# Order of scatter, padding and expert loads between attention and experts of a fused attention and mixture-of-experts kernel

**Profiler page.** How to read it: one execution, slowest core, us unless ns; L and a number is a source line. 1 busy time by engine, 2 the same in 40 slices (tenths; PEclk the granted TensorE clock), 3 DMA queues, 4 the chain that set the end, 5 groups by cost and what they waited for, 6 DMA issues and landing times.

```text
span 1113.5 us, 31293 instructions
## 1 busy us (share of the span) xinstructions
PE 1009.6 (91%) x10616; PEld 841.8 (76%) x10617; DVE 704.8 (63%) x1780; ACT 446.6 (40%) x940; POOL 363.1 (33%) x377
## 2 busy tenths in 40 slices
PE   5799999999999999999999872499999999999985
PEld 4687777778777787777877551388888888888864
DVE  3402678878888888888888636356555555565543
ACT  2365454445554455544544340223323333233221
POOL 3300123324433244333433244024333333333322
PEclk9899999999999999999999875699999999999998
DMA  8598224331433224331343377464433333333321
GB/s 286 174 320 284 72 74 152 133 108 62 151 143 131 84 96 151 139 131 65 120 151 133 131 285 252 93 198 64 57 50 52 54 48 51 52 48 43 42 34 20
DMA packets 104521, 131.72 MB, mean 118 GB/s; under 512 B 56640, under 2 KB 93696, under 8 KB 96928
## 3 DMA queue, kind: packets, MB, share of 16 engines
q1 hardware_dynamic: 85552, 107.63, 29.6%
q0 software_dynamic: 13488, 18.27, 9.5%
q10 hardware_dynamic: 5440, 5.28, 1.5%
HBM read 63.39 MB, written 58.44 MB: 109 GB/s over the span
## 4 chain that ended last, share of the span: by engine, by line
PE 52%; issue 24%; DVE 14%; POOL 5%; DMA 1%; ACTq 1%; ACT 1%; SPq 0%; POOLq 0%; DVEq 0%
PE bank L578 52%; DVE w_all L1290 5%; DVE w_all L1284 2%; POOL shift L503 2%; POOL rstd L495 1%; POOL rstd L508 1%; DVE w_all L1298 1%; DVE w_all L1310 1%; DVE w_all L1305 1%; DVE w_all L1287 1%; DMA rows_by_expert<-rows,pos_u 1%; DVE w_all L1339 1%; DVE w_all L1280 1%; DMA rows_by_expert<-pad_row 1%; POOL rows_by_expert L525 0%
## 5 line engine op out<-in xcount | busy, mean ns | idle before, releaser
L578 PE MATMUL bank<-w_all 32*128 32x64 f32 (+5 forms) x6016 | 448.6, 279 | 35.0 <-DVE w_all L1310 10.7
L578 PEld LDWEIGHTS bank<-w_all 32*128 32x128 f32 (+4 forms) x6016 | 348.4, 158 | 113.2 <-issue 50.3
L578 PE MATMUL bank<-sxt,w_all 128*128 128x256 f16 (+1 forms) x1872 | 202.9, 265 | 30.9 <-DMA sxt<-rows_by_expert 30.2
L1183 ACT ACTIVATE stage<-bank,b_all 128x256 f32<-128x256 f32 (+1 forms) x312 | 124.9, 452 | 258.1 <-PE bank L578 257.2
L578 PEld LDWEIGHTS bank<-sxt,w_all 128*128 x1872 | 173.7, 98 | 55.7 <-issue 32.9
L578 PE MATMUL bank<-w_all,hid_s 128*128 x1704 | 192.5, 273 | 5.9 <-DVE hid_s L1583 5.3
L578 PEld LDWEIGHTS bank<-w_all,hid_s 128*128 128x128 f16 x1704 | 165.4, 98 | 28.0 <-issue 8.9
L564 POOL DMA_INDIRECT out<-ys,tails x71 | 115.4, 1625 | 30.6 <-issue 27.5
L1581 DVE CAST hid_s<-stage 128x512 f16<-128x512 f32 (+1 forms) x156 | 63.6, 408 | 82.1 <-ACT stage L1183 78.4
L1583 DVE TENSOR_TENSOR hid_s<-stage,hid_s 128x512 f16<-128x512 f32 (+1 forms) x156 | 100.6, 645 | 5.4
L490 POOL TENSOR_TENSOR pool_tick<-pool_tick 128x1 f32<-128x1 f32 x87 | 20.4, 234 | 249.6 <-DMA out<-ys,tails 112.4
(11 more groups left out here) (175 smaller groups left out, 1025.3 us busy)
## 6 DMA issues: line engine op xcount, KB each, us to landing
stage<-fw SPq DMA_DIRECT2D x16, 1024.0 KB, 6.8
z_weights<-w_all SPq DMA_DIRECT2D x8, 2048.0 KB, 8.4
w_all<-z_weights SPq DMA_DIRECT2D x16, 1024.0 KB, 6.5
w_split<-hid_s SPq DMA_DIRECT2D x16, 1024.0 KB, 4.9
w_all<-w_split SPq DMA_DIRECT2D x8, 2048.0 KB, 7.8
w_all<-x_t SPq DMA_DIRECT2D x16, 256.0 KB, 3.0
out<-acc ACTq DMA_DIRECT2D x16, 256.0 KB, 2.1
sxt<-rows_by_expert SPq DMA_TRANSPOSE x156
```

Source lines behind the costliest of these rows:

```text
L578: return nc.tensor.matmul(o, l, r, start=first, stop=last, skip_group_check=True)
L1183: last = A(hid[:, f, 0:n_rows], bank[n][:, (f % 2) * TB:(f % 2) * TB + n_rows], ACT.Gelu_apprx_tanh, scale=1.0 / W_SCALE, bias=b1_all[:, b ...
```

**Old kernel.**

| what | value |
|---|---|
| median of three runs | 1117.4 us (1116.78 to 1119.05) |
| the profiled execution's own time | 1115.26 us |
| its span in the profile | 1113.5 us |
| mean granted TensorE clock | 0.962 |
| TensorE busy | 1009.6 us (91% of the span) |
| VectorE busy | 704.8 us (63%) |
| ScalarE busy | 446.6 us (40%) |
| GpSimd busy | 363.1 us (33%) |

**Computes.**

```python
m = _layernorm(x, ln2_g, ln2_b)
xt = m.reshape(-1, Dd)                                # 4096 tokens x 256
probs = softmax(xt @ Wg)                              # 8 experts
wts, idx = top_k(probs, 2)
wts = wts / sum(wts)
h1 = gelu(einsum('td,edf->etf', xt, W1) + b1)         # 256 -> 1024
ye = einsum('etf,efd->etd', h1, W2) + b2              # 1024 -> 256
moe_out = sum(wts * ye[idx, token])
return x + moe_out
```

**Modification.** It acts on the stretch between the last attention group and the experts. GpSimd sends the scatter of group 14 ahead of the second norm of group 15. The padding's places are computed from the counts without the last group, 512 rows of padding instead of 256 are written for each expert, and the scatter of group 15 waits for the padding to have landed. The loads of experts 4 to 6 move between the row loads of tiles 1 to 3, and that of expert 7 behind them. ScalarE runs one small Gelu on a cleared tile ahead of its wait for the tables.

```diff
+PAD_ROWS = TB + GT            # 256 + 256
         def fill_up(queue, experts):
             queue.wait_ge(s["tables_made"], START + 1)
-            pads = pad_row[:, :].bitcast(I32).unsqueeze(1).to_broadcast([P, ST, ROW // 2])
+            pads = pad_row[:, :].bitcast(I32).unsqueeze(1).to_broadcast([P, PAD_ROWS // P, ROW // 2])
             for e in experts:
-                at = queue.value_load(pad_at[0:1, e:e + 1], min_val=0, max_val=E * REGION)
-                queue.dma_start(xs[bass.ds(at, TB), :].rearrange("(n p) w -> p n w", p=P), pads).then_inc(s["pads_out"], 16)
+                at = queue.value_load(pad_at[0:1, e:e + 1], min_val=0, max_val=E * REGION - PAD_ROWS)
+                queue.dma_start(xs[bass.ds(at, PAD_ROWS), :].rearrange("(n p) w -> p n w", p=P), pads).then_inc(s["pads_out"], 16)
...
# SyncE
-            sp.wait_ge(s["pv_ready"], START + NG * NT)
-            expert_in(4)
-            expert_in(5)
-            halves_out(NG - 1)
-
             sp.wait_ge(s["zero_rows"], START + 32)
             fill_up(sp, range(0, E, 2))
+            halves_out(NG - 1)
...
                 load(row, k)
                 if k:
                     load_tails(row_before, k - 1)
+                    if k == 1:
+                        sp.wait_ge(s["split_out"], START + NG * 16)
+                        sp.wait_ge(s["acc_made"], START + NG)
+                        sp.wait_ge(s["gate_ready"], START + NG)
+                        sp.wait_ge(s["m_made"], START + NG)
+                        sp.wait_ge(s["pv_ready"], START + NG * NT)
+                    expert_in(UNROLL + k - 1)
                 row_before = row
-
-            sp.wait_ge(s["split_out"], START + NG * 16)
-            sp.wait_ge(s["acc_made"], START + NG)
-            sp.wait_ge(s["gate_ready"], START + NG)
-            sp.wait_ge(s["m_made"], START + NG)
-            for e in range(6, E):
-                expert_in(e)
+            expert_in(E - 1)
...
# GpSimd
-            def scatter(i):
+            def scatter(i, last=False):
                 pool.wait_ge(s["rows_made"], START + i + 1)
                 pool.wait_ge(s["pos_made"], START + i + 1)
+                if last:
+                    pool.wait_ge(s["pads_out"], START + (E + 1) * 16)
...
+            scatter(NG - 2)
             second_norm(NG - 1)
-            scatter(NG - 2)
             expert_rows(NG - 1)
-            scatter(NG - 1)
+            scatter(NG - 1, last=True)
...
# ScalarE
             keep_context(NG - 1)
+            wait("zero_rows", 32)
+            fill_up(act, range(1, E, 2))
             keep_second_norm(NG - 1)
             keep_logits(NG - 1)
             router(NG - 1)
             put_out(NG - 1)
-            wait("zero_rows", 32)
-            fill_up(act, range(1, E, 2))
+            wait("ticks_cleared", 1)
+            A(tables_tick[:, 0:1], tables_tick[:, 1:2], ACT.Gelu_apprx_tanh).then_inc(s["gelu_loaded"], 1)
             wait("tables_made", 3)
...
# VectorE
+            V.memset(tables_tick[:, :], 0.0).then_inc(s["ticks_cleared"], 1)
...
                 if finish:
                     keep_ranks(g)
                     rank_rows(g)
+                if not begin:
+                    pad_places()
                 keep_weighted(h, 0)
                 keep_weighted(h, 1)
...
+            def pad_places():
+                link(V.tensor_tensor(pad_at_f[:, :], count, region0[:, :], ALU.add))
+                V.tensor_copy(pad_at[:, :], pad_at_f[:, :]).then_inc(s["tables_made"], 1)
+            count = before[:, 0, :]
             groups(NG, begin=False)
...
             rank_rows(NG - 1)
-            link(V.tensor_tensor(pad_at_f[:, :], count, region0[:, :], ALU.add))
-            V.tensor_copy(pad_at[:, :], pad_at_f[:, :]).then_inc(s["tables_made"], 1)
```

More of the change, by code:

```diff
@@ L175, in bass_adaln_attn_ffn @@
         tick_s = sb("tick_s", [P, 2])
+        tables_tick = sb("tables_tick", [P, 2])
         pool_tick = sb("pool_tick", [P, 2])
@@ L258, in bass_adaln_attn_ffn @@
                  "logits_kept ex_made stage_in high_made split_made split_out m_made rows_made ranks_ready ranks_kept pos_made scattered acc_out "
-                 "w_in pads_out tables_made zero_rows h_ready h_kept hid_split hi_made "
+                 "w_in gelu_loaded ticks_cleared pads_out tables_made zero_rows h_ready h_kept hid_split hi_made "
                  "ye_ready y_biased ye_kept added ").split()
@@ L1522, in _, with link @@
                 groups(i)
+            def link(ins):
+                then(ins, "table_steps")
+            def pad_places():
+                link(V.tensor_tensor(pad_at_f[:, :], count, region0[:, :], ALU.add))
+                V.tensor_copy(pad_at[:, :], pad_at_f[:, :]).then_inc(s["tables_made"], 1)
+            count = before[:, 0, :]
             groups(NG, begin=False)
@@ L1531, in _ @@
             rank_rows(NG - 1)
-            def link(ins):
-                then(ins, "table_steps")
-            count = before[:, 0, :]
-            link(V.tensor_tensor(pad_at_f[:, :], count, region0[:, :], ALU.add))
-            V.tensor_copy(pad_at[:, :], pad_at_f[:, :]).then_inc(s["tables_made"], 1)
             V.tensor_scalar(count_2[:, 0:E], count, float(P), None, ALU.subtract)
```

**Estimate beforehand.** Only latency was taken to bound the kernel in the gap where TensorE idles 30.2 us. Row loads starting 8 us sooner, at 696 instead of 703.9, with little or no stall, gave 1109.4 us, range 1106 to 1114.

**After the run.**

| | before | changed |
|---|---|---|
| median, runs | 1117.4 us (1114.49 to 1121.24), 9 runs | 1112.78 us (1110.95 to 1115.55), 9 runs |
| profiled execution, its span | 1115.26 us, 1113.5 us | 1112.78 us, 1111.0 us |
| gap, from the start of the last logits' matmuls to the first expert matmul | 35.0 us | 26.2 us |
| first expert matmul to the end | 402.6 us | 409.6 us |

The account below looks back on a forecast made before the run.

Parts of the forecast that it names:

- The scatter of the last group but one (group 14), sent ahead of the second norm, takes 5.2 us off: Gap before the experts: scatter starts near 663, lands near 677 to 680, routing at 681.5 becomes the release; gain 5.2 us.
- The padding, issued early, is off the chain of waits: Gap before the experts: padding of twice the rows, issued from 664 to 673 us, is off the chain.
- The last scatter lands 5 to 6 us after its issue ends, and the row loads start near 696 us: End of the gap: scatters issued to about 691, landing near 696; row loads start at 696 instead of 703.9, 8 us sooner.
- The expert loads between the row loads cause little or no stall: Expert stage: expert loads take about 8 us apiece, row loads 5 to 6, a tile about 10; little or no stall.
- The slower ending that the prediction named: Row loads queue behind 2 MB expert loads four times, some 3 us each, 12 us in all: 1121 us; chance slower 0.07.

**Why the prediction was right in direction, and which of its steps failed.**

The prediction said 8 us faster (1109.4 us, range 1106 to 1114); measured was 1112.78 us against 1117.4 us, 4.6 us faster. A second comparison gave 1113.27 us against 1120.42 us, 7.2 us faster (ratio 0.992, 0.989 to 0.9951, or 5.5 to 12 us). So the direction is sure, and the forecast size is near the second result, but by another way than forecast: one step failed and cost 7 us, two others missed and cancelled, and a part of the gain lies where the prediction put nothing. That the time fell into the range is in part luck.

**Main cause.** The change shortened the time in which TensorE waits between attention and experts by about 9 us, and gave about 7 us of it back about 40 us after the first expert matmul. Over two profiles of each kernel the gap from the start of the last logits' matmuls to the first expert matmul went from 35.0 and 36.2 us to 26.2 and 27.1 us. In exchange TensorE stopped for 3.9 us (4.75 us in the second profile) at the fifth tile of rows (tile 4, counted from 0), whose row load was issued behind a chain of four expert loads, and the next 48 matmuls took 8.25 us (7.85) instead of 5.40, at a granted clock of 0.50 to begin with. With the load of the last expert (expert 7) put behind the row load of that tile, and TensorE's wait for all eight experts split so that it waits for seven first, the stop vanished, the stretch from the first expert matmul to the end fell from 409.6 us to 403.9 us, and the kernel took 1108.91 us against 1113.27 us on the same chip.

**Point by point.**

- The scatter of the last group but one (group 14), sent ahead of the second norm, takes 5.2 us off: right. It was issued at 662.5 instead of 673.5 us and VectorE's wait of 5.6 us for it disappeared. With this swap alone the gap was 30.4 us against 35.0 and 36.2, and the kernel's ratio was 0.9964 (0.9936 to 0.9991).
- The padding, issued early, is off the chain of waits: wrong. Its last write was issued at 672.1 us and landed at 687.0, 14.8 us later, and the last scatter, which had its places at 682.4, waited for it until 687.2. It cost nearly 5 us against a free path.
- The last scatter lands 5 to 6 us after its issue ends, and the row loads start near 696 us: wrong in the other direction, which by luck covered the step before. The scatter landed 1.5 us after its issue ended (2.44 us with the issue of 0.96 us); padding and expert loads were no longer under way beside it. Row loads started at 694.9 us.
- The expert loads between the row loads cause little or no stall: this is the step that failed. It cost 7 us, more than the 3.4 us between forecast and first result. The single terms were right (a load of 2 MB takes 8 to 9 us, a row load 5 to 6 us, a tile 10.5 us), but the sum along SyncE's program was not taken. Loads 4 to 6 landed at 714.4, 723.3 and 732.2 us, load 7 followed, and the row load of tile 4 came behind all of them at 734.2 us and landed at 743.9 us; TensorE had been free for it since 740.3 us. In the kernel before only two expert loads stood ahead of this row load, behind four row loads that did not wait for anything.
- The slower ending that the prediction named had a stall at four row loads of 3 us each, 12 us in all. There was one stall, at one place, and nearly half of its price was the clock.
- The traces show less than the measured gain: from the logits to the end the change saves 1.9 us on the mean of two profiles each (438.5 to 436.6 us), and the medians differ by 4.6 and 7.2 us. The rest lies ahead of the logits and stays open. Single executions of the kernel before differ there by 7.4 us; the logits began at 673.1 to 683.4 us in four profiles of kernels with the padding as it was, and at 675.2 to 679.2 us in five with the early padding, so no shift shows beyond that spread. In the last group there is no gain: from the ranks of group 14 to the logits it was 14.6 us before and 15.1 us after.

**What each part is worth.** The scatter moved alone gives about what the whole change gave in the first comparison (ratios 0.9964 and 0.9959), and from the logits to the end its one profile is shorter, 433.8 us against 435.8 and 437.4. The expert loads moved alone bring 2.3 to 3.5 us in the gap and lose about 3 us at the fifth tile (ratio 1.0002, 0.998 to 1.0025). The early padding needs the loads out of the gap: with two expert loads back in it, the padding's last write took 21.7 us to land, and the gap was 33.6 us, 3.2 us longer than with the scatter alone. Scatter and loads alone add up to 6.9 to 9.3 us of gap, and the whole change gave 8.8 to 9.1, so no run shows that the early padding is worth anything; scatter and loads together without it were not tried.

The Trainium skill, page "DMA: Bandwidth & Descriptors", section "Issuing engines are not separate DMA queues", says that DMAs started by the scalar, sync or gpsimd engine run on the same 16 DMA engines and interleave. The traces agree: the padding issued by ScalarE landed in 6.0 us at the median before, in 13.5 us after (twice the size, other company), and at that same size in 17.4 us when the load of expert 4 went out beside it on SyncE's queue, in the kernel with two expert loads back in the gap. The last two, from the list of DMA issues (KB each, median us to landing):

```profile
rows_by_expert<-pad_row ACTq DMA_DIRECT2D x4, 530.0 KB, 13.5
```

```profile
rows_by_expert<-pad_row ACTq DMA_DIRECT2D x4, 530.0 KB, 17.4
```

**What to carry to other kernels.**

When loads are moved out of an idle gap into a busy stretch, walk the issuing engine's program once in order, with every wait for a landing in it, up to the first load that is not prefetched yet, and compare the time with when the consumer is free; single terms that all fit do not show a chain of four. Look also for the coarse wait on the consumer's side ("all weights are in"), which makes the last, least urgent load the deadline. And a group of transfers made early is off the path only if its landing is sized with what will fly beside it, not with how long it took alone.

**What the runs showed of the hardware that was not expected.**

- A stop of TensorE can cost more than its length. After idle times of 3.89 and 4.75 us a group of 48 matmuls took 8.25 and 7.85 us, after 2.31 us it took 7.08 us (granted clock 0.57 from 748 to 752 us), after 1.73 us the usual 5.41 us (granted clock 1.00). The granted clock behind the stop of 3.89 us was 0.50 (1.2 GHz) from 745 to 748 us, 0.74 to 752, and 1.00 (2.4 GHz) from there. The Trainium skill, page "TensorE: Matmul & The Clock Gate", Part 1, says that the slow clock is the default state and that activity releases it; the order of these windows agrees.
- The landing of an indirect scatter differed threefold with what was under way beside it. The last of the four DMAs of group 14's scatter took 7.64 us from issue in the kernel before, beside expert loads (8.07 us in its second profile), and 3.99 us at the same place of the program when only these loads were moved away. The last one of the changed kernel took 2.44 us, in a stretch (690 to 700 us) with a DMA share of 0.22.
